# A recurrence kernel: order of argument and output phases, layout of stored inputs, and an unpeeled loop

## The diff under test

Three things change. The scaled inputs of even and odd steps are stored by separate DMAs, with another order of the batches for the even steps, so that a chunk's inputs are loaded by 6 DMAs in place of 12 (of the same total size). In the recurrence each step now has one argument phase and one block of output matmuls, that of the step before; before, the even step had both argument phases and the odd step both outputs. The last body is no longer peeled: it runs the same code and computes values that nobody reads, with two semaphore increments in place of the loads that it would wait for.

```diff
--- before.py
+++ after.py
@@ -320,13 +320,15 @@
                     for c in range(3):
                         sp.dma_start(d["lnp"][c, bass.ds(h * 4 + f, 1)].rearrange("a (q p) e -> p (a q) e", p=P),
                                      lparts[:, r, c, :].rearrange("p (q e) -> p q e", e=DI)).then_inc(stored, 16)
-                    for c, part in enumerate((0, 1, 2, 0, 1, 0)):
-                        sp.dma_start(d["hdp"][1:, f % 2, c, bass.ds(h * 2 + f // 2, 1), :].rearrange("(q p) a e -> p (q a) e", p=P),
-                                     hparts[:, r, part, :].rearrange("p (q e) -> p q e", e=DI)).then_inc(stored, 16)
-
-                    sp.wait_ge(stored, (h * 4 + f) * 144 + 160)
+                    for odd in range(2):
+                        place = h * 2 + f // 2 if odd else h + f // 2 * 2
+                        for c, part in enumerate((0, 1, 2, 0, 1, 0)):
+                            rows_out = d["hdp"][1:, f % 2, c, bass.ds(place, 1), :].rearrange("(q p o) a e -> o p (q a) e", p=P // 2, o=2)
+                            sp.dma_start(rows_out[odd], hparts[odd::2, r, part, :].rearrange("p (q e) -> p q e", e=DI)).then_inc(stored, 16)
+
+                    sp.wait_ge(stored, (h * 4 + f) * 240 + 256)
                     sp.sem_inc(slot_free, 1)
-            sp.wait_ge(stored, 16 * (1 + 9 * B))
+            sp.wait_ge(stored, 16 * (1 + 15 * B))
             sp.wait_ge(kept, 16 * (1 + B))
 
         @block.vector
@@ -658,7 +660,7 @@
 
         arg_loaded, mv_loaded = (arg_loaded0, arg_loaded1), (mv_loaded0, mv_loaded1)
         block = ctx.enter_context(nc.Block())
-        n_arg, n_mv = 1, 14
+        n_arg, n_mv = 1, 8
 
         @block.sync
         def _(sp):
@@ -674,14 +676,12 @@
                 for x in range(2):
                     sp.dma_start(st[64 * x:64 * x + 24, slot, :, :, :].rearrange("r u s n -> r u (s n)"),
                                  d["st"][bass.ds(u0, CH)].rearrange("u r s n -> r u (s n)")).then_inc(mv_loaded[slot], 16)
-                    for term in range(2):
-                        lo = 64 * x + 12 * term
-                        steps = d["hdp"][bass.ds(u0 + term, CH)]
-                        sp.dma_start(mv[lo:lo + 12, slot, 0::2, :, :].rearrange("r u o e -> r u (o e)"),
-                                     steps[0::2, :, :, 2 * x:2 * x + 2, :].rearrange("u k c o e -> (k c) u (o e)")).then_inc(mv_loaded[slot], 16)
-                        for o in range(2):
-                            sp.dma_start(mv[lo:lo + 12, slot, 1::2, o, :],
-                                         steps[1::2, :, :, 2 * o + x, :].rearrange("u k c e -> (k c) u e")).then_inc(mv_loaded[slot], 16)
+                    lo = 64 * x
+                    sp.dma_start(mv[lo:lo + 12, slot, :, :, :].rearrange("r u o e -> r u (o e)"),
+                                 d["hdp"][bass.ds(u0, CH), :, :, 2 * x:2 * x + 2, :].rearrange("u k c o e -> (k c) u (o e)")).then_inc(mv_loaded[slot], 16)
+                    for o in range(2):
+                        sp.dma_start(mv[lo + 12:lo + 24, slot, :, o, :],
+                                     d["hdp"][bass.ds(u0 + 1, CH), :, :, 2 * o + x, :].rearrange("u k c e -> (k c) u e")).then_inc(mv_loaded[slot], 16)
 
             def store(g):
 
@@ -705,6 +705,8 @@
                     sp.wait_ge(mv_used, c + 1)
                     load(c + 2, slot)
                 store(i)
+            sp.sem_inc(arg_loaded[0], 16 * n_arg)
+            sp.sem_inc(mv_loaded[0], 16 * n_mv)
             store(NB - 1)
             sp.wait_ge(y_stored, (NB + 1) * 32)
             sp.wait_ge(filled, NB * 16)
@@ -789,11 +791,9 @@
                 if v == 7:
                     ins.then_inc(rot_used, 1)
 
-            def body(i, last):
+            def body(i):
                 for m in range(BODY // 2):
-                    more = not (last and m >= BODY // 2 - 2)
                     for j in (2 * m, 2 * m + 1):
-                        end = last and j == BODY - 1
                         if j % 8 == 0:
 
                             pe.wait_ge(rot_ready, i * (BODY // 8) + j // 8 + 1)
@@ -802,14 +802,14 @@
 
                             pe.wait_ge(aq_ready, i * (2 * BODY) + 2 * j + half + 1)
                             pe.sem_inc(pe_passed, 1)
-                            if not end:
-                                inputs(i, j + 1, half)
-                                rotate(i, j, half)
-                            if j % 2 == 0:
-                                if more:
-                                    arguments(i, m + 2, half)
-                            else:
-                                output(i, j - 1 + half)
+                            inputs(i, j + 1, half)
+                            rotate(i, j, half)
+                            if j % 2 != half:
+                                arguments(i, m + 2, j % 2)
+                            elif j > 0:
+                                output(i, j - 1)
+                            if j == BODY - 1 and half == 1:
+                                output(i, j)
 
             for n in range(2):
                 for part in range(2):
@@ -817,9 +817,8 @@
 
             for half in range(2):
                 inputs(0, 0, half, only=True).then_inc(q_ready, 1)
-            with pe.Fori(0, NB - 1) as i:
-                body(i, False)
-            body(NB - 1, True)
+            with pe.Fori(0, NB) as i:
+                body(i)
 
         @block.vector
         def _(dve):
@@ -859,17 +858,12 @@
                 act.wait_ge(rot_used, (i + 1) * (BODY // 8))
                 nc.scalar.activation(yb[:, :, :], ys[:, :, 0:DI], ACT.Copy).then_inc(y_banks, 1)
 
-            def body(i, last):
-                for m in range(BODY // 2):
-                    if not (last and m >= BODY // 2 - 2):
-                        decay(i, m + 2)
-                copy_out(i)
-
             decay(0, 0)
             decay(0, 1)
-            with act.Fori(0, NB - 1) as i:
-                body(i, False)
-            body(NB - 1, True)
+            with act.Fori(0, NB) as i:
+                for m in range(BODY // 2):
+                    decay(i, m + 2)
+                copy_out(i)
 
         @block.gpsimd
         def _(pool):
```

## The computation

```python
dt = softplus(x @ W_dt.T + b_dt + dt_bias)
dtA = dt[..., None] * A                       # A = -exp(A_log)
A_bar = (1.0 + dtA / 2.0) / (1.0 - dtA / 2.0)
B_bar = dt[..., None] / (1.0 - dtA / 2.0)

def step(state, inp):
    A_t, Bb_t, B_t, x_t, C_t, c_t, s_t = inp
    state = A_t * state + Bb_t * B_t[:, None, :] * x_t[:, :, None]
    real, imag = state[..., :half], state[..., half:]
    state = concatenate([real * c_t - imag * s_t, real * s_t + imag * c_t], -1)
    return state, einsum('bds,bs->bd', state, C_t)
...
out = swapaxes(ys, 0, 1) * z                  # then layer norm and W_out
```

## Baseline

| | value |
|---|---|
| time, median of 3 | 2182.95 us (2181.89 to 2191.58) |
| profiled execution, own time | 2190.02 us |
| its span in the profile | 2188.4 us |
| TensorE matmuls (PE) busy | 1356.3 us, 62% of the span |
| VectorE (DVE) busy | 1269.5 us, 58% |
| ScalarE (ACT) busy | 776.2 us, 35% |
| GpSimd (POOL) busy | 974.2 us, 45% |
| 393 to 1062 us (most of the recurrence): PE, DVE, ACT busy | 654.48, 427.03, 299.14 us of 669.00, granted clock 0.99 |
| 112 to 306 us (most of `phase_steps`): PE, DVE, ACT, POOL busy | 0.00, 109.85, 78.16, 144.20 us of 194.00 |

### Its profile

One profiled execution on the slowest core, in us unless ns is written; L12 is line 12 of the kernel. 1 busy time (PEld: TensorE's weight loads), 2 busy tenths in 40 slices (PEclk: granted clock), 3 DMA queues, 4 the chain that ended last, 5 costly groups with the idle time before them and its releaser, 6 DMA issues. The chain is left out here.

```text
span 2188.4 us, 69676 instructions
## 1 busy us (share of the span) xinstructions
PE 1356.3 (62%) x24537; PEld 985.2 (45%) x24538; DVE 1269.5 (58%) x2588; ACT 776.2 (35%) x1140; POOL 974.2 (45%) x1226
## 2 busy tenths in 40 slices
PE   4500015799999999999524344059999986774000
PEld 2200014577777777777423232025555546664000
DVE  5585535466666666666498588866666641221333
ACT  3553412344444444444311212015555552332000
POOL 4367843455545445555124122024444433443776
PEclk9755558899999999999855576559999997997555
DMA  2054446435445334444343152222222215996222
GB/s 57 21 179 126 114 124 194 92 92 103 94 98 101 92 99 100 95 102 95 97 143 96 32 173 92 82 68 81 79 79 79 78 42 166 287 307 206 61 66 61
DMA packets 247007, 238.13 MB, mean 109 GB/s; under 512 B 31727, under 2 KB 218541, under 8 KB 246953
## 3 DMA queue, kind: packets, MB, share of 16 engines
q1 hardware_dynamic: 211321, 171.40, 28.3%
q0 software_dynamic: 21808, 53.48, 10.0%
q10 hardware_dynamic: 13824, 12.59, 1.8%
HBM read 140.48 MB, written 99.91 MB: 110 GB/s over the span
## 5 line engine op out<-in xcount | busy, mean ns | idle before, releaser
L839 DVE TENSOR_TENSOR c_aq<-c_q,c_a 128x256 f32<-128x256 f32 x1024 | 434.2, 424 | 254.5 <-PE c_q L774 225.4
L774 PE MATMUL c_q<-c_aq,c_rot 64*64 64x128 f32 x8176 | 426.8, 271 | 3.1 <-issue 3.1
L853 ACT ACTIVATE c_a<-c_args,c_half_ln 128x1024 f32<-128x1024 f32 x256 | 285.1, 1114 | 356.0 <-PE c_args L726 356.0
L787 PE MATMUL c_ys<-c_aq,c_cy 64*64 64x256 f32 x4096 | 321.2, 378 | 1.4 <-issue 1.1
L1704 DVE TENSOR_REDUCE a_top<-a_psA 128x1 f32<-128x512 f32 (+3 forms) x352 | 216.7, 639 | 108.4 <-PE a_psA L1611 103.6
L1760 ACT ACTIVATE a_pt<-a_psB 128x512 f32<-128x512 f32 (+1 forms) x352 | 188.9, 562 | 232.2 <-PE a_psB L1625 231.6
L762 PE MATMUL c_q<-s_mv,s_st 64*64 64x128 bf16 x4096 | 256.9, 221 | 10.4 <-DMA s_mv<-hdp 2.8
L774 PEld LDWEIGHTS c_q<-c_aq,c_rot 64*64 64x64 f32 x8176 | 229.3, 134 | 42.4 <-issue 5.7
L719 PE MATMUL c_args<-s_alog,c_sel 64*64 64x512 bf16 x1024 | 208.5, 384 | 11.5 <-DMA s_marg<-lnp 5.8
L726 PE MATMUL c_args<-s_marg,c_sel 56*64 56x256 bf16 x2048 | 205.1, 277 | 0.0
L885 POOL TENSOR_TENSOR c_rot<-c_eye_j,s_cos_c 128x512 f32<-128x512 f32 x64 | 66.9, 1045 | 261.6 <-PE c_ys L787 259.9
(11 more groups left out here) (307 smaller groups left out, 2843.8 us busy)
## 6 DMA issues: line engine op xcount, KB each, us to landing
qk<-q_parts SPq DMA_DIRECT2D x48, 384.0 KB, 4.0
hdp<-t_hparts SPq DMA_DIRECT2D x48, 256.0 KB
s_st<-st SPq DMA_DIRECT2D x128, 96.0 KB
s_mv<-hdp SPq DMA_DIRECT2D x256, 48.0 KB
s_mv<-hdp SPq DMA_DIRECT2D x512, 24.0 KB
rows<-s_zeros SPq DMA_DIRECT2D x32, 384.0 KB, 2.4
x_x<-rows POOLq DMA_DIRECT2D x48, 256.0 KB, 5.9
x_w<-keys_values ACTq DMA_DIRECT2D x96, 128.0 KB, 3.8
```

Of the source, the lines that this page charges most:

```text
L774: ins = nc.tensor.matmul(q[64 * y:64 * y + 64, half, x, 0:P], rot[64 * x:64 * x + 64, slot, v, :], aq[64 * x:64 * x + 64, j % 4, y, cols], ...
L787: ins = nc.tensor.matmul(ys[64 * y:64 * y + 64, x, 0:DI], cy[64 * x:64 * x + 64, slot, y, 64 * v:64 * v + 64], aq[64 * x:64 * x + 64, j % ...
L839: nc.vector.tensor_tensor(aq[:, j % 4, :, cols], q[:, half, :, 0:P], a[:, j % RING_A, :, cols], ALU.mult).then_inc(aq_ready, 1)
L853: ins = nc.scalar.activation(a[:, at:at + 2, :, :].rearrange("p u y e -> p u (y e)"), args[:, :, :], ACT.Tanh, bias=half_ln2[:, 0:1], scal ...
```

## A guess before measuring

The recurrence between about 393 and 1062 us, with TensorE busy almost throughout, was taken to set that stage's end. Terms -13 + 7 - 2.5 - 1 + 2.5 = -7 us gave 2176 us, range 2155 to 2190.

## On the chip

About level: a run takes 0.39% less time than it did.

| | before | after |
|---|---|---|
| median | 2183.73 us (11 runs) | 2176.49 us (11 runs) |
| ratio after to before | | 0.9961, 95% interval 0.9945 to 0.9976 |
| profiled execution, span | 2188.4 us | 2174.0 us |
| first copy-out of the recurrence to its last (31 bodies) | 651.38 us | 640.65 us |
| of that, the last body | 25.89 us | 20.63 us |

In a second comparison, on another chip, the same changed kernel gave a ratio of 0.9925 (0.9900 to 0.9950), 2171.31 against 2188.36 us; see the last experiment. The change makes the kernel faster by 0.4 to 0.75%, 8 to 17 us, and the recurrence in the traces is 10.7 us shorter. Of these, 5.5 us come from the 30 bodies before the last and 5.3 us from the last body.

The account below looks back on a forecast made before the run.

Parts of the forecast that it names:

- the 0.11 us: Recurrence: round trip of one half, at least 1.11 us against 1.00 of TensorE work; stays in each of 256 pairs, worth nothing.
- The wait at a chunk's edge: Recurrence, first product of a new chunk: 0.32 us idle, about 0.2 avoidable; 64 x 0.2 = 13 us less.
- The uneven edge of a body: Each loop body starts with 0.28 us of products and ends with two outputs: 0.22 us more, 32 x 0.22 = 7 us.
- The unpeeled end: End of the recurrence, last body no longer peeled: saves about 1 us.
- The first loads come earlier: Start of the recurrence: fewer load issues bring the first inputs earlier, 2.5 us less; 2.6 us is waited for them.
- The split stores: Store stage: twelve half-size stores in place of six at 0.79 us each; about 2.5 us more after the last batch.
- The order with the body's edge: Recurrence: the 13 us less at chunk edges together with the 7 us more at body edges, forecast at 6 us.

Follow-up runs that it names:

- the last experiment: Changed kernel with old storage and 15 load DMAs put back, 2178.71 us (0.9954), and changed kernel again, 2171.31 us (0.9925), on one chip, against the kernel before, 2188.36 us.

## Review

### Why the prediction was right in its sum, and where its terms were off

The measured outcome, 0.4 to 0.75% faster, has two main causes of like size. In the traces the recurrence is 10.7 us shorter. Of that, 5.3 us come from the last body, which took 25.89 us as a peeled copy and 20.63 us in the loop, and 5.5 us from the bodies before it, of which most took 20.62 in place of 20.83 us. Each cause was also measured alone. With the last body unpeeled and nothing else changed the kernel was 7.4 us faster (ratio 0.9966, 0.9952 to 0.9980). With the new order alone it was 5.9 us faster (0.9973, 0.9956 to 0.9991), though in that trace the recurrence was only 3.9 us shorter, since some loads came late. The new stores and loads alone gave nothing (1.0005, 0.9991 to 1.0019), but they keep loads from coming late under the new order: with the old ones put back into the changed kernel the recurrence took 4.0 us more, 644.63 against 640.67 us.

A half-step is the work of one half of the channels in one step; two steps make a pair of four half-steps, two with an argument phase and two with an output.

- **The argument phases stay neighbours, so the reordering itself doesn't remove the 0.11 us by which every second argument half-step is late.** Right. An ordinary pair of steps takes 0.50 + 0.61 + 0.71 + 0.71 = 2.53 us before and after. That each step now has one argument phase and one output sounds like alternation; written out over both halves, output-argument-argument-output is the old cycle shifted by one half-step.
- **The wait at a chunk's edge loses 0.25 us because it stands where the round trip of a half (TensorE, VectorE's multiply and back) is late; the new order hides most of it, 13 us.** Right. The pair at the edge was 0.25 us longer than an ordinary one, and the one in the middle of a body is 0.08 us longer now: 64 x 0.17 = 11 us. That it is the wait and not the load was shown from two sides. With the fewer loads alone the gap stayed. With the wait moved to a half-step that has time to spare, the bodies whose load was there took 20.31 us, against 20.83 - 2 x 0.25 = 20.33.
- **The uneven edge of a body costs 0.22 us, 7 us in all.** Right: 2.75 against 2.53 us in the trace. Together 20.83 + 0.22 - 2 x 0.17 = 20.71 us; most bodies measured 20.62, and the last 0.09 us, 3 us over the recurrence, was not traced.
- **The unpeeled end saves about 1 us.** That it saves was right, the size was wrong by a factor of five. I had counted one stall at the entry to the peeled copy. The trace of the kernel before has four stalls on the weight loader in that body, 1.21, 1.86, 1.24 and 1.50 us, with nothing waited for, and they stand 256, 256 and 255 TensorE instructions apart. In the Trainium skill, "Runtime: NRT & Kernel Launch", section "Instruction fetch mechanics", an engine's instructions come in blocks of 16 KiB (256 instructions) fetched by the sequencer's own DMA queue, and the price of crossing into the next block is "mostly hidden". The blocks fit the trace, by the spacing of the stalls and by the instruction queue, which carried 5 packets and 0.08 MB fewer without the peeled copy. The hiding doesn't: here the measurement decides, and a crossing in this dense TensorE code, run for the first time, cost 1.2 to 1.9 us.
- **The first loads come earlier, 2.5 us.** Missed. From the same event ahead of the recurrence to its first copy-out, the new order took 36.80 and 36.47 us with the old loads, and 36.35 and 36.79 us with the new. The wait for the first inputs did get shorter, but the time came back within the first body. There TensorE stood still with nothing waited for, at the same instruction in every trace, for 1.5 to 2.5 us with the new loads and at most 0.82 us with the old. The stops of that first pass, too, are 255 to 258 instructions apart, so they read as waits for code; why this one is longer with the new loads stays open.
- **The split stores add 2.5 us.** Missed. The last store is issued 4.2 us later, but the phase ends with GpSimd's scatters: the next phase began at 312.28 us against 312.23, and in all nine traces 7.9 us after the last scatter. The prediction read the row of the queue, not what ends that phase.
- **Not in the prediction:** the loads of a chunk land close to their use. With the shorter bodies and the old 15 DMAs a chunk TensorE waited for a load 7 to 10 times between 430 and 1030 us; with 9 DMAs 1 to 3 times. In the Trainium skill, "Perfetto Trace Analysis", section "DMA Instruction — HWDGE (DVE, Sync)", the time shown for a DMA is its issue, not its data movement. The traces agree: each issue shows as 0.3 us, while with the wait moved 1.2 us forward TensorE waited up to 2.6 us for the load.

So 2176 us was met partly since errors cancelled. The earlier start and the dearer stores, 2.5 us each way, were both nothing and cancelled in the sum. The order with the body's edge was forecast at 6 us and gave 5.5 in the traces. The unpeeled body was forecast at 1 us and gave 5.3. With the measured terms the sum is 10.7 us in place of 7, about 2172 us. The first comparison gave 2176.49 us and the second 2171.31; their ratios, 0.9961 and 0.9925, lie 8 us apart, which is more than the forecast's sum was off. That the first fell on the forecast is luck.

### What to carry to other kernels

Write a reordering out as a cycle over everything that is interleaved, before crediting it with anything; then look at where the waits and the loop's edge fall in it, since a wait of 0.25 us costs nothing where its engine has time to spare and all of it where the engine is late. A peeled iteration of a big body is not free on a fully busy engine: here a body that ran once took 5 us longer than one in the loop, and the first pass through the loop had stops of the same kind. And a buffer that shows no waits may still have little to spare, which shows only when its consumer gets faster: moving the wait forward in a test kernel measures the margin.

### What the runs showed of the hardware that was not expected

- TensorE's peeled, straight-line body stood still four times for 1.2 to 1.9 us, 5 to 6 us and 255 or 256 instructions apart; in the loop the same work ran without such a stop.
- A store DMA of half the size (128 KB) took 608 ns to issue where the whole one took 788 ns, both in the median: cutting in two cost 1216 for 788 ns of queue time.
- The same 171.4 MB in 207481 packets took 32.2% of the DMA engines' time, and in 211321 packets 28.3%; fewer and larger DMAs were not less engine time here, though their data landed earlier. The difference lies in the recurrence's loads: from 393 to 1040 us the DMA engines were busy 56% of the time with the new ones and 44 to 47% with the old, at 97 to 98 GB/s; from 112 to 306 us, where the stores are, it was 49 and 50%.
